# A two-layer expert kernel: a POOL wait given up, two loads merged, the first weight splits in another order, 14 warm-up matmuls instead of 16

## The diff under test

Shared comes in two transfers instead of three, row 0's `w0` in one instead of two. POOL's halved bias of row 2 no longer waits for row 1's layer-0 result. The first splits get other places: ScalarE rounds w1's first half and shared's last piece ahead of the first GELU, VectorE rounds shared's second piece ahead of row 0's residual; POOL takes the rest of shared's last piece, VectorE the rest of x of row 2. ScalarE rounds x of row 2 inside the first step and `w1` pieces one step later. Two warm-up matmuls go.

```diff
+SHARED_LOADS = ((0, DOWN1 // 2), (DOWN1 // 2, W1))
-WARM = 16
+WARM = 14
...
             def load_shared(n):
-                lo, hi = SHARED_PIECES[n]
+                lo, hi = SHARED_LOADS[n]
...
-                if b:
-                    sp.dma_start(raw[:, :], w).then_inc(w0_loaded[b % W0_RING], 16)
-                    return None
-
-                sp.dma_start(raw[:, 0:DOWN0], w[:, 0:DOWN0]).then_inc(w0_loaded[b], 16)
-                return raw[:, DOWN0:W0], w[:, DOWN0:W0]
+                sp.dma_start(raw[:, :], w).then_inc(w0_loaded[b % W0_RING], 16)
...
-            down_to, down_from = load0(0)
+            load0(0)
             load0(1)
-            sp.dma_start(down_to, down_from).then_inc(down0_loaded, 16)
             load_shared(1)
             load1(0, 1)
-            load_shared(2)
             load_x(1)
             load0(AHEAD)
             load1(0, 2)
...
             def halve_bias(b):
 
                 pool.wait_ge(w0_loaded[b % W0_RING], b // W0_RING * 16 + 16)
-                pool.wait_ge(x1_done, b)
+                if b > AHEAD:
+                    pool.wait_ge(x1_done, b)
...
             rest_shared(0)
-            pool.wait_ge(x1_lo_done, 1)
+            pool.wait_ge(shared_split[1], 1)
             rest_w1_first(0)
+            rest_shared(2)
             rest_w1_first(1)
-            rest_x(AHEAD)
             halve_bias(AHEAD)
             rest_w0(AHEAD, 0)
-            rest_w1(2, 0, 2, 0)
-            rest_w1(1, 1, 1, 0)
+            rest_w1(2, 0, 1, 0)
+            rest_w1(1, 1, 2, 0)
...
# ScalarE, step loop
                     if first and s == 0:
+                        round_x(AHEAD)
                         round_w0(AHEAD, 0)
-                        round_w1(0, 0, 2, 0, first=True)
...
                     if first and s == 1:
+                        round_w1(0, 0, 2, 0, first=True)
+                        round_w1(0, 0, 1, 1, first=True)
+                    elif first and s == 2:
                         round_w1(0, 0, 2, 1, first=True)
...
+            def round_w1_first(n):
+                lo, hi = W1_FIRST[n]
+                act.wait_ge(w1_loaded[1][0], 16)
+                nc.scalar.copy(w1_hi[1][:, lo:hi], w1_raw[1][0][:, lo:hi]).then_inc(w1_hi_first[n], 1)
...
# ScalarE, start
             silu(0)
             silu(1)
-            round_shared(1)
             nc.scalar.activation(table_out[:, 1:2], table_in[:, :], ACT.Gelu_apprx_tanh)
+            round_w1_first(0)
+            round_shared(2)
             gelu(0, 0)
-            lo, hi = W1_FIRST[1]
-            act.wait_ge(w1_loaded[1][0], 16)
-            nc.scalar.copy(w1_hi[1][:, lo:hi], w1_raw[1][0][:, lo:hi]).then_inc(w1_hi_first[1], 1)
-            round_x(AHEAD)
-            round_w1(0, 0, 1, 1, first=True)
+            round_w1_first(1)
             layer1(0, 0, first=True)
...
# VectorE
+            def rest_x(b):
+                dve.wait_ge(x_hi_done, b - AHEAD + 1)
+                nc.vector.tensor_tensor(row(x_lo, b), row(x, b), row(x_hi, b).bitcast(F32),
+                                        ALU.subtract).then_inc(x_first_lo, 1)
...
+                    if first and s == 0:
+                        rest_x(AHEAD)
...
             product0(0)
+            round_shared(1)
             residual0(0)
             round_x1(0)
             rest_x1(0)
             rest_shared(1)
             product0(1)
-            lo, hi = W1_FIRST[0]
-            dve.wait_ge(w1_loaded[1][0], 16)
-            nc.vector.tensor_copy(w1_hi[1][:, lo:hi], w1_raw[1][0][:, lo:hi]).then_inc(w1_hi_first[0], 1)
-            round_shared(2)
             product(0, 0, 0)
-            rest_shared(2)
             layer1(0, 0, first=True)
...
# TensorE
             def down0_first(b):
-
-                if b == 0:
-                    pe.wait_ge(down0_loaded, 16)
...
             def up0(b):
 
                 pe.wait_ge(w0_lo_done, (b - AHEAD) * 2 + 1)
-                pe.wait_ge(x_lo_done, b - AHEAD + 1)
+                if b == AHEAD:
+                    pe.wait_ge(x_first_lo, 1)
+                else:
+                    pe.wait_ge(x_lo_done, b - AHEAD)
```

More of the change, by code:

```diff
@@ L181, in program @@
         w0_loaded = [sem(f"w0_loaded{j}") for j in range(W0_RING)]
-        down0_loaded = sem("down0_loaded")
-        shared_loaded = [sem(f"shared_loaded{n}") for n in range(len(SHARED_PIECES))]
+        shared_loaded = [sem(f"shared_loaded{n}") for n in range(len(SHARED_LOADS))]
         w1_loaded = [[sem(f"w1_loaded{k}_{j}") for j in range(2)] if k else None for k in range(MLPS)]
@@ L190, in program @@
         x_hi_done = sem("x_hi_done")
+        x_first_lo = sem("x_first_lo")
         x_lo_done = sem("x_lo_done")
@@ L495, in layer1 @@
                         round_x(b + AHEAD + 1)
+            def round_w1_first(n):
+                lo, hi = W1_FIRST[n]
+                act.wait_ge(w1_loaded[1][0], 16)
+                nc.scalar.copy(w1_hi[1][:, lo:hi], w1_raw[1][0][:, lo:hi]).then_inc(w1_hi_first[n], 1)
             def round_shared(n):
                 lo, hi = SHARED_PIECES[n]
-                act.wait_ge(shared_loaded[n], 16)
+                act.wait_ge(shared_loaded[1 if n else 0], 16)
                 nc.scalar.copy(w1_hi[0][:, lo:hi], w1_raw[0][0][:, lo:hi]).then_inc(shared_hi_done[n], 1)
@@ L549, in round_shared @@
                 lo, hi = SHARED_PIECES[n]
-                dve.wait_ge(shared_loaded[n], 16)
+                dve.wait_ge(shared_loaded[1], 16)
                 nc.vector.tensor_copy(w1_hi[0][:, lo:hi], w1_raw[0][0][:, lo:hi]).then_inc(shared_hi_done[n], 1)
```

## What the kernel has to compute

```python
def layer0(x, cond, W_up, b_up, W_gate, b_gate, W_down, b_down):   # x 8x256x128, hidden 256
    e = argmax(cond, -1)
    up   = einsum("bsd,bhd->bsh", x, W_up[e])   + b_up[e][:, None]
    gate = einsum("bsd,bhd->bsh", x, W_gate[e]) + b_gate[e][:, None]
    return einsum("bsh,bdh->bsd", silu(up) * gate, W_down[e]) + b_down[e][:, None]

def mlp(x, g, u, d):                                               # hidden 512
    return (gelu(x @ g) * (x @ u)) @ d

def layer1(x, cond, gate, up, down, shared):
    w, sel = top_k(softmax(cond), 2)
    w = w / w.sum(-1)
    return sum_k(w[:, k] * mlp(x, gate[sel_k], up[sel_k], down[sel_k])) + mlp(x, *shared)

x = x + layer0(x, cond_8, ...)
x = x + layer1(x, cond_8, ...)
```

## Where the time went without the edit

| what | value |
|---|---|
| median of 3 runs | 133.82 us (133.62 to 134.61) |
| the profiled execution's own time | 133.76 us |
| its span in the profile | 132.0 us |
| TensorE matmul busy | 123.5 us, 94% |
| ScalarE busy | 99.7 us, 76% |
| VectorE busy | 90.9 us, 69% |
| POOL busy | 86.4 us, 65% |
| granted TensorE clock | 1.00 |

### Its profile

One profiled execution on the slowest core, in us unless ns is written; L12 is line 12 of the kernel. 1 busy time (PEld: TensorE's weight loads), 2 busy tenths in 40 slices (PEclk: granted clock), 3 DMA queues, 4 the chain that ended last, 5 costly groups with the idle time before them and its releaser, 6 DMA issues.

```text
span 132.0 us, 2837 instructions
## 1 busy us (share of the span) xinstructions
PE 123.5 (94%) x1012; PEld 120.3 (91%) x1012; DVE 90.9 (69%) x177; ACT 99.7 (76%) x185; POOL 86.4 (65%) x75
## 2 busy tenths in 40 slices
PE   5999975797999999999999999999999999999991
PEld 4788964796999999999999999999999999999990
DVE  3468846059863996489765995399748977658591
ACT  3459785596877997799859987799769964986660
POOL 0210826999968798669956995879954982497000
DMA  2799997058359303950187006700383010001001
GB/s 78 216 324 271 405 422 289 0 182 271 148 191 324 128 0 53 366 222 0 25 310 297 9 0 219 282 22 0 76 286 160 5 42 2 0 0 42 2 0 40
DMA packets 5790, 18.85 MB, mean 143 GB/s; under 512 B 784, under 2 KB 1936, under 8 KB 5776
## 3 DMA queue, kind: packets, MB, share of 16 engines
q1 hardware_dynamic: 5632, 18.41, 40.3%
q10 hardware_dynamic: 144, 0.26, 0.7%
HBM read 17.62 MB, written 1.05 MB: 141 GB/s over the span
## 4 chain that ended last, share of the span: by engine, by line
PE 74%; DMA 7%; POOL 6%; SPq 4%; DVE 3%; issue 2%; ACT 1%; DVEq 0%; POOLq 0%
PE up_ps L697 9%; PE up_ps L701 9%; PE up_ps L698 9%; PE gate_ps L697 8%; PE gate_ps L698 8%; PE gate_ps L701 8%; PE out_ps L697 8%; PE out_ps L701 8%; PE out_ps L698 8%; DMA w_raw<-w 6%; POOL w_lo L328 4%; POOL w_lo L316 1%; SPq L259 1%; DMA route_sb<-cond 1%; DVE h_lo L638 1%
## 5 line engine op out<-in xcount | busy, mean ns | idle before, releaser
L328 POOL TENSOR_TENSOR w_lo<-w_raw,w_hi 128x512 fp32r<-128x512 f32 (+1 forms) x31 | 56.2, 1837 | 10.9 <-ACT w_hi L424 10.5
L627 DVE SCALAR_TENSOR_TENSOR up_ps<-gelu_h,mix,up_ps 128x512 f32<-128x512 f32 x31 | 23.4, 754 | 28.4 <-PE up_ps L701 25.6
L453 ACT ACTIVATE gelu_h<-gate_ps 128x512 f32<-128x512 f32 (+1 forms) x49 | 28.8, 589 | 12.4 <-PE gate_ps L701 11.8
L638 DVE TENSOR_TENSOR h_lo<-up_ps,h_hi 128x512 fp32r<-128x512 f32 x47 | 32.1, 684 | 0.1
L697 PE MATMUL up_ps<-x_hi,w_hi 128*128 128x256 f32 x107 | 29.7, 277 | 1.0 <-POOL w_lo L316 1.0
L697 PE MATMUL gate_ps<-x_hi,w_hi 128*128 128x256 f32 x107 | 29.9, 279 | 0.7 <-POOL w_lo L328 0.7
L698 PE MATMUL gate_ps<-x_hi,w_lo 128*128 128x256 f32 x107 | 29.7, 278 | 0.0
L701 PE MATMUL gate_ps<-x_lo,w_hi 128*128 128x256 f32 x107 | 29.6, 277 | 0.0
L701 PE MATMUL up_ps<-x_lo,w_hi 128*128 128x256 f32 x107 | 29.6, 277 | 0.0
L698 PE MATMUL up_ps<-x_hi,w_lo 128*128 128x256 f32 x107 | 29.6, 276 | 0.0
L697 PE MATMUL out_ps<-h_hi,w_hi 128*128 128x256 f32 x96 | 27.0, 281 | 2.3 <-DVE h_lo L638 2.3
(11 more groups left out here) (94 smaller groups left out, 180.3 us busy)
## 6 DMA issues: line engine op xcount, KB each, us to landing
w_raw<-w SPq DMA_DIRECT2D x16, 768.0 KB, 5.5
w_raw<-w SPq DMA_DIRECT2D x7, 386.5 KB, 5.8
out_t<-x SPq DMA_DIRECT2D x8, 128.0 KB, 4.7
w_raw<-shared SPq DMA_DIRECT2D x3, 256.0 KB, 4.1
x<-x_t SPq DMA_DIRECT2D x1, 512.0 KB, 8.3
w_raw<-w SPq DMA_DIRECT2D x1, 258.5 KB, 2.9
x<-x_t ACTq DMA_DIRECT2D x1, 256.0 KB, 3.6
x<-x_t SPq DMA_DIRECT2D x1, 256.0 KB, 6.8
```

The lines of the kernel that those rows point to most:

```text
L328: nc.gpsimd.tensor_tensor(w1_lo[k][:, lo:hi], w1_raw[k][odd][:, lo:hi], w1_hi[k][:, lo:hi].bitcast(F32), ALU.subtract).then_inc(w1_split[k ...
L453: nc.scalar.activation(gelu_h[s % H_RING][:, cols], gate1_ps[s % GATE_RING][:, cols], ACT.Gelu_apprx_tanh).then_inc(gelu_done, 1)
L627: ins = nc.vector.scalar_tensor_tensor(h_at(s, parts)[:, cols], gelu_h[r][:, cols], mix[:, bass.ds(b * TOP_K + k - 1, 1)], up, ALU.mult, A ...
L638: nc.vector.tensor_tensor(h_lo[r][:, cols], h_at(s, parts)[:, cols], h_hi[r][:, cols].bitcast(F32), ALU.subtract).then_inc(h_lo_done, 1)
```

## Measured

New time over old: 0.9746, so faster.

The changed kernel takes 130.6 us as a median (130.33 to 130.91, four runs) against 133.89 us before. The ratio is 0.9746, with a 95% interval from 0.9702 to 0.9791: faster by 2.5%, or 3.3 us. The forecast was 131.5 us with 130.7 as its lower end, so the direction was right, and the gain was put too small by 1 us.

A forecast was written before the change was run, and what follows sets the result against it. It took the stage before 31.5 us as bound by POOL's queue and the sigmoid, silu, h_lo chain behind it: 2.6 us won, 2.3 us kept after a later start, so 131.5 us, between 130.7 and 132.7 us.

The forecast's parts named there:

- where the kernel is bound: TensorE has no idle time from 31.5 us; only the stage before, with 4.0 us of standstill, can move the end.
- dropping the wait pays: POOL ahead of row 2's halved bias: 3.58 us idle until row 1's residual; the new kernel drops that wait.
- the size of a split on POOL: POOL after w1's landing: three splits of 1.5 us each, from a pair that took 3.02 us.
- where POOL starts: POOL works from 13.8 us, after w1's landing near 13.1 us.
- the late landing that was feared most: w1 landing 3 us later than thought, holding ScalarE, POOL and VectorE in order; time would be 134.5 us.
- the bias and the split of w0: POOL behind its three splits: 1.4 us together, so w0 is ready at 19.7 us instead of 22.3.
- 0.3 us taken off for the later start: Row 0's w0 in one transfer starts first matmuls 0.3 us later, ScalarE's first GELU behind w1's landing; 2.3 us kept.
- The three sizes: On POOL: splits at 1.5 us each, work from 13.8 us, bias and w0 together 1.4 us.
- the 2.3 us that were forecast: Whole kernel: 2.6 us won through POOL's chain, of which 2.3 us were kept.
- the feared stall behind w1's landing: ScalarE's first GELU stands behind w1's landing; a landing 3 us later than thought would give 134.5 us.

## Afterwards

### Why the gain was larger than forecast: POOL's queue, the size of a split and a late start that cost nothing

**The main cause.** POOL stood still for 3.58 us because the halved bias of row 2 waited for row 1's layer-0 result, and everything behind it on POOL, up to the sigmoid of row 2, came that much later. With the wait alone given up the kernel took 131.01 us instead of 133.81. In every profile but one TensorE makes its last stop for a chain that begins with this sigmoid (sigmoid on POOL, silu and h_lo on VectorE), and the distance from the sigmoid's end to the matmul that TensorE resumes with is the same whatever was changed:

| kernel | time, us | POOL's first w1 split starts | POOL idle ahead of the bias | sigmoid ends | TensorE resumes | distance |
|---|---|---|---|---|---|---|
| before | 133.89 | 13.59 | 3.58 | 29.14 | 31.45 | 2.31 |
| the whole change | 130.6 | 13.53 | 0 | 25.81 | 28.13 | 2.32 |
| the wait alone given up | 131.01 | 14.52 | 0 | 26.54 | 28.85 | 2.31 |
| the change with the wait | 131.96 | 13.18 | 2.13 | 27.38 | 29.69 | 2.31 |
| the change with the old transfers | 130.68 | 13.79 | 0 | 26.04 | 28.36 | 2.32 |
| the change with 16 warm-ups | 130.66 | 13.71 | 0 | 25.98 | 28.29 | 2.31 |
| the change with one more subtraction on POOL | 131.9 | 13.55 | 0 | 27.04 | 29.36 | 2.32 |
| the wait given up and 14 warm-ups | 131.03 | 14.34 | 0 | 26.49 | 28.82, no stop | 2.33 |

In the last row TensorE had lost 1.60 us earlier, at 18.95 us, waiting for another h_lo of VectorE, and reached the same matmul just when its h_lo was done (28.66 us). The profiled executions took 104.5 to 104.7 us more than their sigmoid's end, all eight of them: 133.76 us less 29.14 before, 130.33 less 25.81 after. So the end of this sigmoid gives the time of each profiled execution to within 0.3 us.

The sigmoid's end moved by 3.33 us from the kernel before to the changed one: 3.58 us of idle time gone, 0.06 us from an earlier start, less 0.31 us of more work on POOL in between.

**Right: where the kernel is bound, and that dropping the wait pays.** The forecast said that only the stretch ahead of 31.5 us can move the end, that POOL's idle time there is what counts, and that the chain behind the sigmoid moves along with POOL. One more subtraction of 1.30 us on POOL made the kernel slower by 1.3 us, which is what a chain without slack does.

**Wrong: the size of a split on POOL.** A split is the subtraction that takes the rest of a rounded weight piece. The forecast put three of them, each 512 wide, at 1.5 us each, half of a pair that took 3.02 us before. Those two were not alike (timelines of POOL, and in the last row of VectorE, in the kernel before):

```profile
13.59 1.32 POOL L334 TENSOR_TENSOR w_lo<-w_raw,w_hi 128x512 fp32r<-128x512 f32 x1 [6.50 <-DVE w_hi L683]
...
14.88 1.73 POOL L334 TENSOR_TENSOR w_lo<-w_raw,w_hi 128x512 fp32r<-128x512 f32 x1
...
14.28 1.18 DVE L556 TENSOR_TENSOR w_lo<-w_raw,w_hi 128x512 fp32r<-128x512 f32 x1
```

The second, of 1.73 us, began while VectorE took the rest of shared's last piece, 1.18 us long there. The change moves that piece to POOL and ends this overlap, and the three splits took 1.30, 1.28 and 1.31 us. From the start of the first to the start of the bias behind them it was 3.76 us and not 4.5: 0.74 us of the shortfall, its largest part.

**Wrong by less: where POOL starts.** It was put at 13.8 us, with w1 landing at 13.1, and was 13.53 us; ScalarE began to round w1 at 12.76, so the late landing that was feared most did not come either. Against it stand the bias and the split of w0, put at 1.4 us together; they took 1.62 us, the bias 0.40 us instead of 0.21. POOL's w1 splits so came 3.36 us earlier, not 2.6.

**Wrong: 0.3 us taken off for the later start.** The forecast took this off because the first matmuls would start 0.3 us later and ScalarE's first GELU would stand behind w1's landing. The first matmul did come 0.39 us later, at 7.17 us instead of 6.78. The first split matmul came 0.78 us later, at 12.09 us instead of 11.31: row 0's last layer-0 matmuls came 0.47 us later (9.84 instead of 9.37 us), and VectorE now rounds shared's second piece, which it could do only at 10.88 us when that had landed, ahead of row 0's residual, so the residual came at 11.22 us instead of 10.44. It cost nothing, because POOL's first split waits for ScalarE's rounding of w1, and ScalarE stood idle ahead of it until w1 had landed:

```profile
12.76 0.62 ACT L498 CAST w_hi<-w_raw 128x512 fp32r<-128x512 f32 x1 [0.31 <-DMA w_raw<-w]
```

In this profile these 0.31 us were all the room there was. With 16 warm-ups instead of 14 the first split matmul moved on to 12.37 us and POOL's first split by 0.18 us, which the time of 130.66 us does not show. The three sizes and the 0.3 us add up to what was missing: 0.74, 0.27 and 0.3 us more, 0.22 us less, so 1.1 us on top of the 2.3 us that were forecast, where 3.3 us were measured.

**Not needed: the feared stall behind w1's landing.** ScalarE's first GELU did move behind the landing, from 12.55 to 13.81 us. TensorE did not stand still for it: its first matmuls with the product of layer 1's first step came at 17.18 us without a stop, against 17.35 us behind a stop of 0.67 us before. What stood ahead of ScalarE's next GELUs and waited for its data had moved away: the rounding of row 2's x (the second GELU came at 14.80 instead of 15.22 us) and of the next w1 transfer (the third came at 16.70 instead of 18.26 us).

**What the rest of the change is worth.** With the wait put back into the changed kernel it took 131.96 us. So the rest gives 1.85 us by itself, by bringing row 1's residual, for which POOL then waits, 1.76 us earlier. With the wait gone there is nothing left to wait for, and it is worth at most some tenths: 131.01 and 131.03 us without it, 130.6 with it, with intervals that overlap. The rows show where they can come from. In the old order POOL's first split waits for a rounding of VectorE that stands behind row 0's residual, and that waits for TensorE: in its three profiles the split began 6.8 to 6.9 us behind the first real matmul (13.59 and 6.78 us before, 14.52 and 7.72 with the wait alone given up, 14.34 and 7.45 with 14 warm-ups as well). As long as POOL stood idle later on, this cost nothing. In the five profiles with the new order the split began at 13.2 to 13.8 us, whether the first real matmul came at 6.74 or at 7.74 us. This fits the difference but does not prove it. The transfers and the warm-ups by themselves made no difference that these runs show.

### What to carry to other kernels

Ask of every wait of an engine that is not the bottleneck whether the data needs it at all: a wait that is right for a reused tile is empty for its first use, and in a queue worked off in order it holds up everything behind it, here for 3.58 us. Sum the work along that queue up to the instruction that the bottleneck last waits for, and take off only what lies on that queue; a later start elsewhere is free only while there is idle time between it and that queue, here 0.31 us. When a group of a few instructions gives a mean, look at them one by one before using it for work that will run beside other neighbours.

### What the runs showed of the hardware

A split of POOL and an instruction of VectorE slowed each other where they overlapped and VectorE subtracted two tiles of SBUF or cast one. The timelines of POOL and VectorE, first in the kernel with the wait alone given up, then in that with 14 warm-ups as well:

```profile
15.81 1.74 POOL L334 TENSOR_TENSOR w_lo<-w_raw,w_hi 128x512 fp32r<-128x512 f32 x1
```

```profile
14.40 1.50 DVE L552 CAST w_hi<-w_raw 128x512 fp32r<-128x512 f32 x1 [0.21 <-DMA w_raw<-shared]
...
16.42 1.19 DVE L557 TENSOR_TENSOR w_lo<-w_raw,w_hi 128x512 fp32r<-128x512 f32 x1
```

A split of POOL took 1.74 us beside a subtraction of VectorE that took 1.17 us, against 1.28 to 1.31 us and 0.68 us without such a neighbour in the changed kernel. A cast of VectorE that began 0.06 us after one of POOL's splits had begun (14.34 us, 1.28 us long) took 1.50 us instead of 0.42 and ended 0.28 us after the split. VectorE's subtraction for h_lo, which reads one of its tiles from PSUM, still took 0.69 us beside POOL's w1 splits (at 20.97 us in the changed kernel). The Trainium skill, "SBUF — State Buffer", section "Who interferes with whom", says that an instruction of VectorE with two inputs in SBUF contends with a GpSimd instruction that reads SBUF, that a cast contends with GpSimd when it runs in a two-port mode, and that the one issued first holds the shared ports for its whole length while the other waits. The numbers above agree with that; whether the cast ran in such a mode no row shows.

The start of TensorE differed between executions by more than two warm-ups are worth. The warm-ups' weight loads took 4.90 us for 16 in the kernel before, 5.83 and 5.85 us for 16 in two other runs, and 4.56 to 5.62 us for 14; two of 16 are at most 0.73 us of it (5.85 us / 8). In the kernel before, three of these loads fall into each microsecond from 1.6 to 4.6 us, then five and six into the next two; with the wait alone given up it is three in each up to 6.6 us. The granted clock in the rows is 1.00 throughout and does not show this. The Trainium skill, "TensorE: Matmul & The Clock Gate", Part 1, says that the number of slow matmuls at the start of one and the same kernel varies from run to run; the counts above fit this.
